# A new common order for all steps of a fused attention and feed-forward kernel

### What does this kernel compute?

```python
x = x + _L0_xattn_ref(_layernorm(x), ctx_1024, ...)
x = x + _L0_ffn_ref(_layernorm(x), ...)          # ternary weights
x = x + _L1_xattn_ref(_layernorm(x), ctx_1024, ...)
x = x + _L1_ffn_ref(_layernorm(x), ...)          # 4-bit fake quantisation in blocks of 16
x = x + _L2_xattn_ref(_layernorm(x), ctx_1024, ...)
x = x + _L2_ffn_ref(_layernorm(x), ...)          # the four layers below
x = x + _L3_xattn_ref(_layernorm(x), ctx_1024, ctx_1024, ...)
x = x + _L3_ffn_ref(_layernorm(x), ...)          # top 2 of 8 experts

# inside _L2_ffn_ref: 16 heads, 4 groups of keys and values, head size 64, causal
for l in range(L):
    h = _rms(x, ln1_w[l])
    h = _attention(h, wq[l], wk[l], wv[l], wo[l], cos, sin, causal_bias)
    x = jnp.clip(x + h, -100.0, 100.0)
    h = _rms(x, ln2_w[l])
    h = _moe(h, wr[l], wg[l], wu[l], wd[l])      # 8 experts of width 256, top 2
    x = jnp.clip(x + h, -100.0, 100.0)
```

### What does the change do?

The table of places gets new numbers: 1986 of the 2159 steps stand at another place of the common order. Functions, instructions and the table FILL are as they were. Some of its lines:

```diff
 PLACES = {
-    "masks": (2, 299),
-    "context_high": (0, 158),
-    "ln_stats": (3, 7, 77, 101, 114, 150, 236, 286, 297, 347, 368, 460),
-    "keys_low": (12, 224),
-    "constants": (54,),
-    "absolute_sums": (13,),
-    "weights4_low": (225,),
-    "weights4_high": (221,),
-    "aw_low": (335, 358, 367, 381, 661, 782, 816, 883, 1251, 1337, 1342, 1390, 1760, 1837, 1828, 1912),
-    "route": (612, 1017, 1073, 1534, 1591, 1935, 2154),
-    "top_exp": (617, 1032, 1086, 1550, 1594, 1938, 2156),
-    "blend": (618, 1034, 1088, 1552, 1596, 1952, 2157),
-    "own_first": (1971,),
-    "select": (1990,),
+    "masks": (6, 66),
+    "context_high": (1, 118),
+    "ln_stats": (0, 8, 81, 103, 116, 158, 240, 287, 301, 348, 367, 482),
+    "keys_low": (15, 307),
+    "constants": (21,),
+    "absolute_sums": (24,),
+    "weights4_low": (138,),
+    "weights4_high": (120,),
+    "aw_low": (360, 309, 381, 374, 708, 789, 850, 881, 1247, 1328, 1319, 1429, 1857, 1819, 1911, 1893),
+    "route": (615, 1044, 1076, 1558, 1591, 1933, 2154),
+    "top_exp": (634, 1054, 1090, 1564, 1598, 1950, 2156),
+    "blend": (635, 1055, 1092, 1567, 1600, 1951, 2157),
+    "own_first": (1930,),
+    "select": (2110,),
...
-    "shift": (437, 470, 480, 509, 516, 539, 544, 557, 689, 702, 719, 747, 811, 825, 859, 880, 912, 927, 947, 968, 976, 990,
-        1011, 1025, 1197, 1220, 1252, 1271, 1316, 1345, 1382, 1400, 1428, 1445, 1456, 1479, 1493, 1515, 1530, 1543, 1713,
-        1740, 1769, 1805, 1818, 1838, 1864, 1884, 2041, 2068, 2097, 2124),
+    "shift": (440, 449, 471, 504, 510, 534, 550, 563, 689, 706, 727, 758, 791, 826, 849, 885, 897, 915, 929, 969, 973,
+        998, 1015, 1023, 1197, 1219, 1245, 1270, 1304, 1343, 1375, 1393, 1404, 1439, 1478, 1483, 1505, 1519, 1530, 1540, 1716,
+        1733, 1762, 1787, 1821, 1845, 1865, 1884, 2040, 2068, 2099, 2122),
...
 }
```

More of the change, by code:

```diff
@@ L421 @@
-    "constants": (54,),
-    "keys_low": (12, 224),
[L423 to L429, removed]
-    "absolute_sums": (13,),
-    "context_probs": (37, 40, 42, 47, 50, 62, 64, 69, 73, 79, 330, 331, 337, 344, 349, 390, 396, 398, 424, 429),
@@ L432 @@
[L432 to L451, removed]
[39 rows of a table removed]
-    "aw_high": (312, 342, 285, 361, 648, 655, 794, 844, 1214, 1234, 1319, 1361, 1754, 1799, 1777, 1908),
-    "aw_low": (335, 358, 367, 381, 661, 782, 816, 883, 1251, 1337, 1342, 1390, 1760, 1837, 1828, 1912),
-    "square": (373, 529, 600, 694, 980, 1055, 1111, 1213, 1502, 1573, 1636, 1734, 1927, 1987, 2149),
@@ L494 @@
[L494 to L498, removed]
@@ L499 @@
-    "project": (383, 384, 389, 397, 462, 412, 414, 420, 428, 434, 443, 464, 469, 486, 567, 569, 582, 597, 601, 609, 625, 624,
[5 rows of a table removed]
-    "rotate": (385, 387, 392, 409, 415, 418, 433, 444, 448, 481, 483, 495, 570, 574, 587, 605, 620, 643, 662, 704, 721, 729,
[4 rows of a table removed]
-    "rope": (388, 395, 401, 411, 419, 427, 442, 447, 455, 485, 493, 501, 575, 579, 592, 608, 623, 646, 723, 731, 738, 752,
[4 rows of a table removed]
-    "high": (400, 402, 406, 417, 432, 439, 453, 467, 473, 498, 505, 512, 580, 589, 594, 632, 638, 658, 732, 739, 748, 766,
[4 rows of a table removed]
@@ L520 @@
-    "ones_beside_values": (393,),
-    "low": (404, 407, 410, 436, 441, 452, 463, 487, 519, 513, 523, 534, 584, 593, 596, 654, 657, 676, 735, 746, 762, 768, 792,
[4 rows of a table removed]
-    "values_out": (466, 423, 599, 733, 820, 999, 1174, 1261, 1338, 1473, 1716, 1763, 1890, 1939, 2035, 2036),
-    "rows": (413, 422, 426, 431, 445, 459, 477, 484, 504, 506, 511, 514, 527, 530, 546, 548, 677, 684, 690, 695, 703, 711,
[5 rows of a table removed]
-    "max": (421, 425, 430, 438, 468, 476, 494, 499, 507, 510, 517, 521, 536, 538, 550, 554, 680, 687, 693, 698, 707, 713, 725,
[5 rows of a table removed]
@@ L539 @@
-    "shift": (437, 470, 480, 509, 516, 539, 544, 557, 689, 702, 719, 747, 811, 825, 859, 880, 912, 927, 947, 968, 976, 990,
-        1011, 1025, 1197, 1220, 1252, 1271, 1316, 1345, 1382, 1400, 1428, 1445, 1456, 1479, 1493, 1515, 1530, 1543, 1713,
-        1740, 1769, 1805, 1818, 1838, 1864, 1884, 2041, 2068, 2097, 2124),
-    "block": (450, 456, 475, 489, 491, 515, 522, 524, 542, 553, 556, 563, 692, 696, 705, 706, 710, 726, 730, 734, 755, 756,
[6 rows of a table removed]
-    "probs": (458, 461, 478, 492, 496, 520, 525, 532, 547, 558, 566, 568, 699, 701, 708, 709, 717, 728, 744, 753, 758, 761,
[6 rows of a table removed]
@@ L556 @@
-    "select_x": (471,),
-    "values": (472, 474, 482, 497, 500, 533, 537, 540, 560, 572, 576, 577, 714, 716, 720, 742, 745, 749, 751, 776, 779, 799,
[6 rows of a table removed]
-    "normalise": (479, 502, 503, 541, 543, 565, 578, 581, 750, 754, 808, 823, 847, 882, 916, 920, 949, 950, 992, 993, 1024,
-        1027, 1043, 1044, 1249, 1270, 1313, 1340, 1386, 1388, 1438, 1458, 1477, 1490, 1514, 1523, 1542, 1545, 1561, 1562,
-        1750, 1775, 1843, 1846, 1866, 1891, 1909, 1914, 2074, 2104, 2127, 2144),
-    "turn": (488, 508, 518, 549, 551, 571, 583, 586, 763, 774, 814, 834, 855, 893, 931, 940, 955, 957, 1005, 1007, 1031, 1033,
-        1045, 1047, 1267, 1278, 1320, 1356, 1395, 1397, 1444, 1462, 1484, 1497, 1526, 1528, 1549, 1551, 1563, 1565, 1786,
-        1820, 1851, 1870, 1876, 1895, 1916, 1919, 2092, 2106, 2131, 2145),
@@ L570 @@
-    "out": (490, 528, 531, 552, 555, 573, 585, 588, 765, 789, 833, 836, 871, 906, 934, 943, 958, 987, 1010, 1013, 1035, 1037,
-        1046, 1049, 1276, 1281, 1322, 1364, 1405, 1411, 1449, 1475, 1500, 1501, 1533, 1535, 1553, 1555, 1564, 1567, 1798,
-        1823, 1857, 1873, 1880, 1904, 1918, 1921, 2099, 2109, 2133, 2146),
-    "w_high": (562, 595, 610, 613, 616, 628, 631, 650, 1083, 1087, 1090, 1099, 1118, 1125, 1128, 1136, 1595, 1599, 1611, 1619,
-        1623, 1632, 1643, 1650),
-    "wo": (591, 965, 1050, 1486, 1568, 1924),
@@ L576 @@
-    "add_attn": (598, 975, 1054, 1498, 1572, 1926),
-    "w_low": (590, 602, 621, 629, 633, 637, 640, 670, 1095, 1105, 1106, 1124, 1126, 1129, 1132, 1142, 1606, 1608, 1614, 1624,
-        1627, 1652, 1653, 1666),
-    "route": (612, 1017, 1073, 1534, 1591, 1935, 2154),
-    "top": (615, 1020, 1076, 1538, 1593, 1937, 2155),
[3 rows of a table removed]
-    "silu": (622, 626, 636, 647, 653, 665, 669, 678, 1051, 1057, 1062, 1067, 1078, 1082, 1094, 1098, 1112, 1115, 1130, 1134,
-        1152, 1158, 1179, 1186, 1569, 1575, 1581, 1587, 1598, 1603, 1609, 1617, 1626, 1637, 1641, 1655, 1662, 1674, 1694,
-        1703, 1941, 1942, 1947, 1957, 1961, 1968, 1972, 1979),
@@ L587 @@
-    "gate": (627, 634, 641, 649, 659, 667, 675, 683, 1052, 1059, 1065, 1071, 1079, 1085, 1096, 1102, 1113, 1119, 1135, 1147,
-        1155, 1162, 1187, 1190, 1570, 1579, 1584, 1589, 1601, 1605, 1613, 1622, 1630, 1638, 1648, 1658, 1676, 1680, 1704,
-        1707, 1943, 1944, 1951, 1959, 1963, 1969, 1975, 1982),
-    "top_exp": (617, 1032, 1086, 1550, 1594, 1938, 2156),
-    "down": (635, 639, 651, 656, 668, 671, 681, 686, 1060, 1068, 1070, 1080, 1084, 1097, 1100, 1104, 1116, 1133, 1146, 1157,
-        1161, 1170, 1193, 1195, 1574, 1586, 1588, 1602, 1607, 1615, 1625, 1628, 1640, 1646, 1665, 1672, 1682, 1688, 1708,
-        1711, 1946, 1949, 1960, 1962, 1970, 1978, 1980, 1984),
@@ L594 @@
-    "blend": (618, 1034, 1088, 1552, 1596, 1952, 2157),
-    "weigh": (644, 652, 664, 666, 672, 674, 685, 688, 1064, 1072, 1075, 1091, 1092, 1101, 1103, 1108, 1121, 1138, 1151, 1164,
-        1169, 1176, 1196, 1200, 1585, 1590, 1600, 1610, 1618, 1621, 1629, 1633, 1645, 1661, 1673, 1685, 1687, 1692, 1712,
-        1715, 1954, 1958, 1964, 1973, 1977, 1981, 1983, 1985),
-    "add_moe": (691, 1109, 1203, 1634, 1719, 1986),
-    "own_first": (1971,),
-    "own_second": (1993,),
-    "own_high": (1995,),
@@ L602 @@
-    "own_low": (1996,),
-    "select": (1990,),
-    "own_add": (2107, 2122, 2138, 2148),
-    "own_wo": (2105, 2113, 2135, 2147),
+        "masks": (6, 66),
+        "context_high": (1, 118),
+        "ln_stats": (0, 8, 81, 103, 116, 158, 240, 287, 301, 348, 367, 482),
+        "ln_rsqrt": (4, 13, 83, 107, 122, 159, 243, 290, 304, 351, 368, 487),
+        "keys_high": (3, 151),
+        "ln_norm": (7, 16, 86, 112, 129, 162, 248, 293, 308, 353, 370, 507),
+        "x_high": (12, 23, 92, 115, 133, 165, 313, 356),
@@ new lines @@
+        "ln_features": (9, 22, 89, 113, 131, 161, 310, 355),
+        "context_low": (11, 123),
+        "x_low": (14, 27, 93, 121, 134, 170, 314, 358),
+        "constants": (21,),
+        "keys_low": (15, 307),
+        "context_rows": (10, 25, 31, 40, 319, 323, 366, 371),
+        "spread": (2, 5, 19, 195, 227, 237),
+        "context_max": (20, 29, 34, 44, 321, 325, 369, 377),
+        "maxima_out": (32, 52, 328, 382),
+        "place": (17, 18, 26, 212, 234, 242),
+        "maxima": (30, 47, 324, 379),
@@ new lines @@
+        "context_scores": (33, 35, 42, 45, 49, 55, 57, 67, 69, 74, 329, 330, 333, 342, 346, 385, 388, 392, 394, 400),
+        "absolute_sums": (24,),
```

(84 more changed lines are left out.)

### What does the profiler show before the change?

How to read it: one execution, slowest core, us unless ns; L and a number is a source line. 1 busy time by engine, 2 the same in 40 slices (tenths; PEclk the granted TensorE clock), 3 DMA queues, 4 the chain that set the end, 5 groups by cost and what they waited for, 6 DMA issues and landing times. The chain is left out here.

```text
span 697.9 us, 16045 instructions; the slowest of 8 cores (693.8 to 697.9 us)
## 1 busy us (share of the span) xinstructions
PE 617.4 (88%) x5871; PEld 524.7 (75%) x5871; DVE 520.5 (75%) x1432; ACT 337.8 (48%) x741; POOL 276.6 (40%) x387
## 2 busy tenths in 40 slices
PE   3998798467898898999999999999999999789788
PEld 2897575236776796788899787889987879557668
DVE  5557686877898798888579998885999735784453
ACT  2233546023465655766445577654467534265331
POOL 6612481221585416666103475740157430352000
PEclk9999999799999999999999999999999999999999
DMA  7400000002051000001041000002300012700220
GB/s 199 134 1 1 1 1 1 0 0 99 1 154 60 17 11 15 15 2 32 1 119 66 25 16 15 3 31 69 116 28 28 2 32 91 271 3 2 88 94 6
DMA packets 13286, 32.31 MB, mean 46 GB/s; under 512 B 2917, under 2 KB 6143, under 8 KB 13082
## 3 DMA queue, kind: packets, MB, share of 16 engines
q1 hardware_dynamic: 13210, 31.28, 14.5%
HBM read 31.21 MB, written 0.07 MB: 45 GB/s over the span
## 5 line engine op out<-in xcount | busy, mean ns | idle before, releaser
L1975 ACT ACTIVATE probs_block<-psum 128x512 f32<-128x512 f32 x136 | 78.5, 599 | 62.7 <-PE psum L1606 52.3
L2498 DVE TENSOR_REDUCE negmax<-psum 128x2 f32<-128x1024 f32 (+3 forms) x104 | 87.1, 847 | 15.6 <-PE psum L1579 6.5
L1239 POOL TENSOR_TENSOR q_shift<-ident,negmax 64x256 fp32r<-64x256 f32 x104 | 66.8, 642 | 75.5 <-issue 42.7
L1226 POOL TENSOR_TENSOR rot_sin<-rot_sin,rope 128x256 f32<-128x256 f32 x80 | 63.0, 787 | 66.2 <-DVE rot_sin L2471 64.8
L1631 PEld LDWEIGHTS psum<-v_ones,probs_block 128*64 128x64 f32 x2176 | 67.4, 138 | 10.2 <-issue 6.4
L1631 PE MATMUL psum<-v_ones,probs_block 128*64 128x65 f32 x2176 | 73.6, 224 | 1.2 <-ACT probs_block L1975 0.7
L1227 POOL TENSOR_TENSOR rot_cos<-rot_cos,rot_sin 128x256 f32<-128x256 f32 (+1 forms) x88 | 65.1, 740 | 6.9
L2486 DVE TENSOR_TENSOR q_parts<-rot_cos,q_parts 64x256 fp32r<-64x256 f32 (+1 forms) x112 | 58.6, 523 | 9.1 <-ACT q_parts L1967 7.0
L1599 PE MATMUL psum<-q_parts,k_high 128*128 128x512 f32 x136 | 59.9, 441 | 2.5 <-ACT probs_block L1975 1.5
L1569 PE MATMUL psum<-k_high,q_parts 128*128 128x512 f32 (+3 forms) x208 | 54.2, 343 | 8.4 <-DVE negmax L2498 5.8
L1606 PE MATMUL psum<-q_shift,k_low 128*128 128x512 f32 x136 | 57.4, 422 | 3.2 <-POOL q_shift L1239 3.2
(11 more groups left out here) (385 smaller groups left out, 1564.3 us busy)
## 6 DMA issues: line engine op xcount, KB each, us to landing
stream<-in_expert_w SPq DMA_DIRECT2D x32, 384.0 KB, 3.4
stream<-in_expert_w SPq DMA_DIRECT2D x8, 768.0 KB, 6.5
aw<-in_attn_w SPq DMA_DIRECT2D x16, 224.0 KB, 2.6
wo_sb<-in_wo SPq DMA_DIRECT2D x4, 512.0 KB, 3.9
rope<-in_rope SPq DMA_DIRECT2D x1, 1024.0 KB, 4.9
nv_space<-in_nvw SPq DMA_DIRECT2D x1, 768.0 KB, 9.7
work<-in_l1wq SPq DMA_DIRECT2D x1, 512.0 KB
work<-in_l1wk SPq DMA_DIRECT2D x1, 512.0 KB
```

Of the source, the lines that this page charges most:

```text
L1226: link(pool.tensor_tensor(to_s, to_s, angle, ALU.mult))
L1239: ins = pool.tensor_tensor(q_shift[HD:P, g, :, cols], ident[mine, mine].unsqueeze(1).broadcast_to([HD, HPG, HD]), negmax[mine, i % 3, :].u ...
L1975: nc.scalar.activation(probs_block[:, b % PBUFS, :], bank[2 + b % SBUFS], ACT.Exp).then_inc(block_exp, 1)
L2498: nc.vector.tensor_reduce(negmax[:, i % 3, 2 * pair:2 * pair + 2], scores, AX.X, ALU.max, negate=True).then_inc(max_done, 1)
```

### How fast was the old version?

| | before |
|---|---|
| time of the runs | 703.24 us |
| span of the profiled execution, slowest core | 697.9 us |
| spans of the 8 cores | 693.8 to 697.9 us |
| TensorE matmul busy | 617.4 us (88%) |
| TensorE weight load busy | 524.7 us (75%) |
| VectorE busy | 520.5 us (75%) |
| ScalarE busy | 337.8 us (48%) |
| GpSimd busy | 276.6 us (40%) |

### What happened to the run time?

Change in run time: +0.66%.

The kernel with the new order took 708.36 us (median of 4 runs, 706.58 to 709.9) beside 703.37 us before: a ratio of 1.0066, 95% interval 1.0049 to 1.0082. Timed once more, the two took 707.19 and 701.93 us, ratio 1.0078 (1.0061 to 1.0095). The change makes the kernel slower by about 5 us. Some executions of a kernel fall into a slower state, in which the cores of a die show a lower clock; times and ratios here are of the others.

What follows compares the result with a forecast made beforehand. The prediction took TensorE to bound the transformer layers and dependences between engines to bound the rest. It summed 1.4 + 0.3 + 3 + 1 - 2, about 3.7 us less, to 699.5 us, range 690.5 to 708.

Steps and rivals of the forecast that it cites:

- The change adds and removes no instruction, so only waits can go or come.: Whole kernel: premise of the sum, that the new order alters only waits; no size of its own.
- The 3 us for constants, weight splits and masks in "earlier gaps" of the first 245 us: First 245 us, TensorE idle some 50 us: work moved into earlier gaps, absolute sums behind first scores; 3 us less.
- The masks: Stage 4: mask work of 0.29 and 0.42 us leaves its stretch, but ran beside GpSimd's reciprocal root, so gives nothing.
- The low parts of the attention weights, 1.4 us: Last full-size sweeps: next layer's low parts leave VectorE's chain, two pieces of 0.82 and 0.56 us; about 1.4 us less.
- the selection, 0.3 us: Residual's selection moves from the busy stretch at 595 to 630 us into the last attention; estimated 0.3 us less.
- Routing, 1 us less: Layer ends: routing moves behind the first expert's products, worth 0.3 us each, 1 us less in all.
- later shifts, 2 us more: In the sweeps: shifts and values come later, put at 2 us against the gains.
- The rival named for a slower kernel: 52 sweeps, queries' shifts each 0.15 us late: adds 8 us, giving 711 us; slower by over 0.2% had chance 0.32.

### Why was the prediction wrong?

The prediction was 3.7 us less, 699.5 us; measured were 5 us more.

**The step that failed: "The change adds and removes no instruction, so only waits can go or come."** The count stayed, the durations did not. VectorE's 1432 instructions took 537.9 us instead of 520.5. The main cause of the outcome is that the new order puts long GpSimd instructions right behind the reciprocal root of a layer normalisation, so that they start 0.07 us ahead of VectorE's normalisation and hold it: 2.62 us for 0.60 at 58.6 us, 2.53 for 0.60 at 145.1 us, 3.41 for 1.60 at 11.5 us, each on the chain that TensorE waits for. With only the rounding of the 4-bit weights and the placing of the low keys moved away from there (four steps of GpSimd, back to their old places among GpSimd's others) the ratio fell from 1.0078 to 1.0014, 4.5 us. With the old order of the first 80 steps on every engine as well it fell to 0.995. That second part holds the overlap at 11.5 us, 1.8 us, but was put back as a whole, so its cause is shown only in part. That the loss is in the small blocks ahead of the layers was shown by the two halves: with the new order of their steps and the old one for the layers the kernel took 1.0171 of the time before, with the old order for them and the new one for the layers 0.9959.

Not every longer instruction cost time. The largest growth, 9.9 us in the product of the rotation (58.6 to 68.5 us), is in the layers, which became faster, and it stands (68.1 us) in the kernel with the four steps moved and the first 80 old, which is faster than before. What counted was what ran beside VectorE's instructions on the chain.

**The 3 us for constants, weight splits and masks in "earlier gaps" of the first 245 us.** The sign was wrong. The first 197 us became 207. The prediction counted idle time of TensorE as room, but TensorE stood there for work of other engines, the normalisations among it, and part of what moved there is GpSimd work that slows these. The term had no row.

**TensorE's clock.** Not in the sum. In the small blocks 18.8 us were granted at 1.2 GHz before and 34.1 after (medians of the cores, from the traces). What that costs can be read only roughly. Within one execution of the new kernel, from the third of the ten sums that end the small blocks to the last, the core with 27 us at half clock took 149.8 us and those with 48 us took 153.8 to 153.9, so 20 us more at 1.2 GHz went with 4 us. In the kernel before, 20.5 us instead of 13.7 went with only 0.5 us. Since the slowest core counts, the cores' spread (693.8 to 697.9 us before, 698.3 to 708.0 after) is part of the loss. The half clock follows the overlaps in part: with the four GpSimd steps moved away it was 29.9 us, with the first 80 steps old as well 23.9. No run changed the clock alone, so it is not shown as a cause apart from the overlaps.

**The masks.** The prediction had them beside the root, where they give nothing. They ran ahead of it, beside the small GpSimd operation that feeds it, and that one took longer. Before and after:

```profile
139.31 0.53 POOL L1156 TENSOR_SCALAR var_eps<-mean_var 128x2 f32<-128x2 f32 x1 [12.71 <-DVE mean_var L2116]
144.03 0.22 POOL L1156 TENSOR_SCALAR var_eps<-mean_var 128x2 f32<-128x2 f32 x1 [13.18 <-DVE mean_var L2116]
```

From the end of the statistics to the start of the root it was 0.70 us and is 0.39, so moving them gave 0.3 us there. But where they went, at 39.13 us, the second took 1.28 us instead of 0.42.

**The low parts of the attention weights, 1.4 us, and the selection, 0.3 us.** The stretch in which the former stood on VectorE's chain, from the attention result of the third layer's first half to that of its second, went from 95.3 to 94.0 us, and no such piece is left on the chain there. From the clip of the last experts to the first rotation of the last layer it was 6.00 us and is 5.71. Both agree with the forecast in size; neither was tried alone, and the first rests on a loose reading: of the four low parts two went 97 and 83 places later, the other two, one of them on the chain before, 18 and 19 places earlier.

**Routing, 1 us less, and later shifts, 2 us more.** Together with the two above the layers were to gain 0.7 us. They gained 5.4 to 5.7 in the traces and 3 in the time with the old small blocks. TensorE's wait for the maxima of the rows did grow, from 5.8 to 9.5 us, so the direction of the second term was right, but the rest of the layers' order was worth more than was allowed. Which step of it, no run tells.

**The rival named for a slower kernel,** 52 sweeps of the attention each 0.15 us late, is not what happened: the sweeps are in the layers, and those became faster.

### What carries over to other kernels?

Ask of a step that moves into another engine's idle time what runs beside it. In this kernel GpSimd operations of 1 to 2 us cost time where VectorE's chain ran beside them, and the place to look at first is right behind a small GpSimd result that VectorE waits for, as both then start together. When the order of a whole program is judged, cut it in two lists first (old up to a step, new behind): the halves may have opposite signs, and here the good one alone, new layers behind old small blocks, is a faster kernel (0.9959). Putting one engine's whole order back is no such cut, since it brings its own waits (4.70 us of VectorE here).

### What did the runs show of the hardware?

In the profiled execution of the new order six of the eight cores had a granted clock of 0.81 for their last 20 to 23 us. The second profile of the same kernel showed it on two cores, those of two mixtures (four steps moved; old first 80 steps besides) on six and four, there for up to 42 us, those of before and of the other five kernels on none; always on cores in pairs (0 and 1, 2 and 3, 4 and 5, 6 and 7). In the first of these the last layer took 100.3 to 103.0 us with it and 97.2 without (cores 6 and 7), so the last layer's loss in that trace is partly this clock. The kernel's loss doesn't hang on it: in the second profile the two slowest cores, 705.3 and 705.5 us, did not have it. The Trainium skill, "TensorE: Matmul & The Clock Gate", section "Seeing it yourself", has a peak-current limit that takes a whole die to 13/16 of the clock. The height agrees (0.8125); here two of a die's four cores could have it alone. What brings it on in some kernels and executions stays open.

An overlap can hold either engine. Beside the normalisation at 58.6 us GpSimd's instructions of 1.27 and 1.26 us took as long as elsewhere, while VectorE's took four times as long. At 8.46 us of the old order it is the other way round: a GpSimd operation of 0.22 us, begun while VectorE placed the high parts of the keys (1.41 us), took 1.34.
